# Second-layer keys turned by DMA, maxima over two banks, and a query made one stage earlier

## The chip, the cores and the metric

The kernel runs on one core of a Trainium2 chip. The metric is the device time of one execution in microseconds (us); the runs shown are compared by their median. The engines are TensorE (PE, with its weight loads PEld), VectorE (DVE), ScalarE (ACT), GpSimd (POOL), and the DMA queues, here mostly issued by SyncE (SP).

## The reference

Two layers of gated cross-attention over one sequence of 1024 rows with 128 features and a context of 6404 rows with 128 features, of which a mask removes some. What is computed, cut to its core:

```
# layer 0
q = norm(x) Wq + bq;  k = ctx Wk + bk;  v = ctx Wv + bv        (context as it is)
x = x + tanh(g_xattn[0]) * softmax(q k^T / sqrt(128)) v
x = x + tanh(g_ffn[0]) * gated cell of norm(x)                  (wf, wi, wc, wo with tanh gates)
# layer 1
q = norm(x) Wq + bq;  k, v from norm(ctx), masked
x = x + tanh(g_xattn[1]) * norm(softmax(q k^T / sqrt(128)) v)
x = x + tanh(g_ffn[1]) * (mixture of 32 experts, top 6 in 2 of 4 groups
                          + shared expert + 0.1 * one anchor expert)
```

All in float32 to the outside. The kernel splits operands into a high and a low fp16 half and forms hi x hi + hi x lo + lo x hi.

## The kernel before

The context is held as 51 key tiles of 128 rows (the last has 4 rows), in 13 groups of four (the last of three). The 1024 query rows are two halves of 512. The attention is done in four phases of 51 tiles each, called phase 0 to 3 here: layer 0 for half 0, layer 0 for half 1, layer 1 for half 0, layer 1 for half 1. The weights Wk are folded into the query, so keys are the context itself: `c_key` and `c_val` for layer 0, `h_key` and `h_val` (the normalised context, scaled by 256 and with 256 added through the row constants) for layer 1.

Each engine has its own list of instructions in an order written out by hand; semaphores connect them. `main(ph)` stands once for each engine and loops over the tiles `i`. For each tile TensorE makes scores three tiles ahead (`scores`, lines 1267 to 1269, three matmuls of 512 columns into one of four banks `sco`), then the value products of tile `i` (`pv`, lines 1298 to 1300, twelve matmuls of 128 columns). ScalarE takes the exponential of the scores twice (`exps`, lines 587 and 588: fp16 high half and fp32), and VectorE or GpSimd subtracts the two to the low half (`low_p`, lines 815 and 403); `P0_LOW` lists the tiles of phase 0 that GpSimd takes.

Softmax is shifted by the row maximum, which is known before a phase starts. `max_mm` (line 1232) multiplies the query of the next phase with the high halves of a key group, and VectorE reduces the bank (`max_g`, line 819); there are 52 such pairs in a phase and `mx_plan` says at which tiles. In phase 0 they stand in tiles 6 to 45 and all use bank `b6`; in phases 1 and 2 they start at tile 24 and alternate between `b6` and `b7`. `shift` then forms the shift and, through a diagonal matrix and a matmul with ones, spreads it. For phase 0 itself the maxima are made in the start-up, `first_max` (lines 1198 and 770), between the transposes of the raw context (`turn`, lines 1162 to 1168).

Layer 1's keys and values are prepared in phase 0: VectorE takes the statistics of a tile (`stats`), GpSimd forms the scale and offset (`column`), ScalarE normalises the rows in place (`prep_rows`, line 595) and casts the high half (`prep_split`, line 610), GpSimd subtracts to the low half (`prep_low`, line 398), TensorE transposes both halves of a group through bank `b7` (`turn_h`, line 1312, up to eight transposes), and ScalarE copies the bank to `h_key` (`prep_out`, line 618). A group comes every three tiles.

`query0` makes the layer-0 query of a half in three pieces: transposes of the normalised rows (line 1134), the projection (line 1178) and small matmuls for the constant (lines 1184 and 1185). For half 0 it is in the start-up; for half 1 its pieces stand in tiles 1, 3 and 4 of phase 0, and `marks(1)` and `marks(2)`, which complete the mask, in tiles 1 and 2 on VectorE.

A column of ones (value 256) beside the values gives the sum of the weights with the value products; `averages` (line 841) takes its reciprocal at a phase's end and scales the result. `pv` of the next phase waits for that. After phase 3 come the experts (`moe`). SP loads their weights into `ctx_nat` once GpSimd has cleared the padding, which comes after the last `prep_low`.

## Time and profile before

| | |
|---|---|
| time, median of 3 runs | 537.81 us (537.32 to 538.96) |
| profiled execution | 542.96 us |
| its span, first to last instruction | 541.2 us |
| PE busy | 492.1 us (91%) |
| PEld busy | 326.3 us (60%) |
| DVE busy | 387.3 us (72%) |
| ACT busy | 374.6 us (69%) |
| POOL busy | 218.5 us (40%) |
| mean granted TensorE clock | 0.984 |

The span is that of one profiled execution. Matmuls are pipelined: the time that a row shows for one contains its tail, so the distance from one start to the next says what it costs its engine. A row's number in brackets is idle time ahead of it, with what ended it.

### The profile page before, as it was taken

How to read it: one execution, taken by the hardware profiler on the slowest of the kernel's cores; microseconds unless marked ns; L12 is line 12 of the kernel's file. 1: busy time of each engine (PE TensorE's matmuls, PEld its weight loads, DVE VectorE, ACT ScalarE, POOL GpSimd, SP SyncE). 2: the span in 40 equal slices, each digit the busy share in tenths (PEclk: the TensorE clock that was granted, in tenths of full speed). 3: DMA queues.
4: the chain of work that ended last, by engine and by line, in shares of the span. 5: the costliest groups of instructions: out<-in, count | busy, mean ns of one | idle time of the engine just before them, and what ended most of it. 6: DMA issues, size and time to landing. Idle time of an engine off the chain costs nothing.

```text
span 541.2 us, 11717 instructions
## 1 busy us (share of the span) xinstructions
PE 492.1 (91%) x4680; PEld 326.3 (60%) x4680; DVE 387.3 (72%) x855; ACT 374.6 (69%) x680; POOL 218.5 (40%) x208
## 2 busy tenths in 40 slices
PE   4979999898989999999999999998999997779996
PEld 2646666565656676556666655566667754346664
DVE  4598568774566565996679699768855576997774
ACT  3553589998967785546899856778889945345553
POOL 3898477786761013550100355102000034346554
PEclk9899999998999999999999999999999997999999
DMA  8410000000009000000300000000059400029800
GB/s 293 95 14 1 2 1 1 1 3 0 2 0 188 15 1 0 1 1 2 101 2 1 1 2 2 1 2 1 2 113 215 94 0 2 0 58 207 176 2 21
DMA packets 20679, 21.97 MB, mean 41 GB/s; under 512 B 7980, under 2 KB 13584, under 8 KB 20368
## 3 DMA queue, kind: packets, MB, share of 16 engines
q1 hardware_dynamic: 20192, 20.82, 16.9%
q8 instruction: 37, 0.61, 0.5%
q10 hardware_dynamic: 432, 0.39, 0.3%
q14 instruction: 18, 0.15, 0.1%
HBM read 20.43 MB, written 0.79 MB: 39 GB/s over the span
## 4 chain that ended last, share of the span: by engine, by line
PE 68%; DVE 18%; ACT 5%; POOL 4%; issue 3%; DMA 1%; SPq 0%; POOLq 0%; ACTq 0%; DVEq 0%
PE acc L1298 7%; PE acc L1299 7%; PE acc L1300 7%; PE bk L1232 6%; PE sco L1267 6%; PE sco L1268 6%; PE sco L1269 6%; DVE mx L770 3%; DVE mx L819 3%; DVE p_lo L815 2%; ACT p_hi L587 2%; PE sco L1198 2%; PE sco L1444 2%; PE sco L1445 2%; PE sco L1446 2%
## 5 line engine op out<-in xcount | busy, mean ns | idle before, releaser
L815 DVE TENSOR_TENSOR p_lo<-p_f,p_hi 128x512 f16<-128x512 f32 x132 | 89.2, 691 | 50.6 <-ACT p_f L588 50.2
L819 DVE TENSOR_REDUCE mx<-bk 128x1 f32<-128x512 f32 (+1 forms) x156 | 98.5, 666 | 34.6 <-PE bk L1232 34.2
L403 POOL TENSOR_TENSOR p_lo<-p_f,p_hi 128x512 f16<-128x512 f32 x72 | 83.7, 1165 | 79.1 <-ACT p_f L588 79.1
L436 POOL TENSOR_TENSOR p_lo<-p_f,p_hi 128x512 f16<-128x512 f32 x42 | 48.9, 1164 | 106.4 <-ACT p_hi L663 106.4
L587 ACT ACTIVATE p_hi<-sco,ck 128x512 f16<-128x512 f32 (+1 forms) x102 | 70.8, 694 | 28.1 <-PE sco L1269 25.4
L587 ACT ACTIVATE p_hi<-sco 128x512 f16<-128x512 f32 (+1 forms) x102 | 63.2, 619 | 29.7 <-PE sco L1269 28.5
L1298 PE MATMUL acc<-h_val,p_hi 128*128 128x129 f16 (+1 forms) x408 | 74.5, 220 | 6.9 <-DVE p_lo L815 5.4
L1298 PE MATMUL acc<-c_val,p_hi 128*128 128x129 f16 (+1 forms) x408 | 75.1, 220 | 3.4 <-DVE p_lo L815 1.3
L1299 PE MATMUL acc<-c_val,p_hi 128*128 128x128 f16 (+1 forms) x408 | 75.0, 221 | 0.0
L1300 PE MATMUL acc<-c_val,p_lo 128*128 128x129 f16 (+1 forms) x408 | 74.9, 220 | 0.0
L1299 PE MATMUL acc<-h_val,p_hi 128*128 128x128 f16 (+1 forms) x408 | 74.4, 220 | 0.0
L1300 PE MATMUL acc<-h_val,p_lo 128*128 128x129 f16 (+1 forms) x408 | 74.3, 219 | 0.0
L588 ACT ACTIVATE p_f<-sco,ck 128x512 f32<-128x512 f32 (+1 forms) x102 | 70.4, 690 | 0.0
L588 ACT ACTIVATE p_f<-sco 128x512 f32<-128x512 f32 (+1 forms) x102 | 63.3, 620 | 0.0
L1298 PEld LDWEIGHTS acc<-h_val,p_hi 128*128 128x128 f16 (+1 forms) x408 | 39.5, 97 | 21.8 <-DVE p_lo L815 10.6
L348 POOL TENSOR_TENSOR lnrs<-lnve,mhalf 128x4 f32<-128x4 f32 x10 | 13.4, 1341 | 97.0 <-DVE lnve L714 60.5
L1298 PEld LDWEIGHTS acc<-c_val,p_hi 128*128 128x128 f16 (+1 forms) x408 | 39.7, 97 | 16.1 <-DVE p_lo L815 3.5
L1299 PEld LDWEIGHTS acc<-c_val,p_hi 128*128 128x128 f16 (+1 forms) x408 | 39.9, 98 | 10.7 <-issue 0.6
L1299 PEld LDWEIGHTS acc<-h_val,p_hi 128*128 128x128 f16 (+1 forms) x408 | 39.6, 97 | 9.8
L663 ACT CAST p_hi<-p_f 128x512 f16<-128x512 f32 x42 | 25.8, 613 | 22.7 <-DVE p_f L1100 22.7
L1300 PEld LDWEIGHTS acc<-c_val,p_lo 128*128 128x128 f16 (+1 forms) x408 | 40.3, 99 | 0.0
L1300 PEld LDWEIGHTS acc<-h_val,p_lo 128*128 128x128 f16 (+1 forms) x408 | 40.0, 98 | 0.0
(278 smaller groups left out, 1282.6 us busy)
## 6 DMA issues: line engine op xcount, KB each, us to landing
ctx_nat<-in_ctx_dram SPq DMA_DIRECT2D x2, 1024.0 KB, 9.2
ctx_nat<-cw_rows SPq DMA_DIRECT2D x2, 1024.0 KB, 13.5
h_val<-cw_rows SPq DMA_DIRECT2D x2, 1024.0 KB, 14.2
ctx_nat<-cw_rows SPq DMA_DIRECT2D x2, 512.0 KB, 6.1
c_val<-cw_rows SPq DMA_DIRECT2D x2, 512.0 KB, 18.2
h_val<-cw_rows SPq DMA_DIRECT2D x2, 512.0 KB, 6.3
h_key<-cw_rows SPq DMA_DIRECT2D x2, 512.0 KB, 19.0
c_val<-cw_rows SPq DMA_DIRECT2D x4, 192.0 KB, 17.5
```

The source lines that it names most:

```text
L403: nc.gpsimd.tensor_tensor(p_lo[:, c % GRP, :], p_f[:, c % GRP, :], p_hi[:, c % GRP, :], ALU.subtract).then_inc(sem("p_low_pool"), 1)
L436: nc.gpsimd.tensor_tensor(p_lo[:, s, :], p_f[:, s, :], p_hi[:, s, :], ALU.subtract).then_inc(sem("hid_lo"), 1)
L587: nc.scalar.activation(p_hi[0:n, s, :], sco[0:n, s, :], ACT.Exp, scale=ATT_SCALE / PROD, bias=away)
L588: nc.scalar.activation(p_f[0:n, s, :], sco[0:n, s, :], ACT.Exp, scale=ATT_SCALE / PROD, bias=away).then_inc(sem("exps"), 1)
L815: V.tensor_tensor(p_lo[0:n, s, :], p_f[0:n, s, :], p_hi[0:n, s, :], ALU.subtract).then_inc(sem("p_low"), 1)
L819: V.reduce_max(mx[:, j, g:g + 1], bank[:, 0:n], axis=AX.X).then_inc(sem("mx"), 1)
L1232: T.matmul(bank[:, 0:n], qs[:, (ph + 1) % 2, j * D:(j + 1) * D], keys[:, 0, g * GRP:min(NT, g * GRP + GRP), :].rearrange("p t d -> p (t d) ...
L1267: T.matmul(sco[:, s, :], kk[:, 0, t, :], q_hi[:, h, :], start=bool(L) or c < GRP, stop=False, skip_group_check=True)
L1268: T.matmul(sco[:, s, :], kk[:, 0, t, :], q_lo[:, h, :], start=False, stop=False, skip_group_check=True)
L1298: T.matmul(out, hi, val[:, C_F:C_F + PVW], start=t == 0 and q % 2 == 0, stop=False, skip_group_check=True)
L1299: T.matmul(out[:, 0:D], hi, val[:, C_L:C_L + D], start=False, stop=False, skip_group_check=True)
L1300: last = T.matmul(out, lo, val[:, C_F:C_F + PVW], start=False, stop=t == FULL, skip_group_check=True)
```

## The change

- `h_val` becomes two planes, high and low, without the column of ones. `turn_h`, `prep_out` and the ones are gone. In their place SP issues two DMA transposes for each group, 26 in all, from `h_val` to `h_key`, each of 128 x 512 fp16, as soon as GpSimd has made the group's low half. The first second-layer maximum (phase 1, tile 24) waits for all of them. SP issues them ahead of the loads of the expert weights.
- `averages` for layer 1 sums the 128 value columns and divides by 128 to get the sum of the weights.
- The rows of layer 1's context are normalised ten in nine tiles instead of four in three; the last group's split falls into phase 1. `COL_AT`, `P0_LOW` and `stats_due` are adapted.
- The maxima in phase 0 alternate between `b6` and `b7`, run in tiles 1 to 42 and are ordered by key group, two quarters of the query at a time.
- The layer-0 query of half 1 is made in the start-up: `norm_a` one group earlier, the normalisation by ScalarE, the first two pieces after `first_max(10)` and `first_max(11)`, the third after the last transposes and ahead of the first shift. `marks(1)` moves there, too; `inv_root(1)` moves into GpSimd's loop over the raw context.
- The shift for phase 1 moves two tiles earlier on VectorE and TensorE, the residual addends to tiles 37 and 40.

```diff
-        h_val = sb("h_val", [128, NT, VW], F16)
+        h_val = sb("h_val", [128, 2, NT, D], F16)
-        P0_LOW = [t for t in range(4, 49) if t not in (9, 10, 11, 18, 19, 20, 30, 31, 32)]
-        COL_AT = (8, 17, 29)
+        P0_LOW = [t for t in range(4, 49) if t not in (9, 10, 11, 19, 20, 21, 33, 34, 35) and t % 4 != 2]
+        COL_AT = (8, 18, 32)
-            if ph == 0 and 6 <= i < 46:
-                n = [2 if m > 9 and m % 3 == 0 else 1 for m in range(6, 46)]
-                k = sum(n[:i - 6])
-                return k, [((k + m) % (NG + 1), (k + m) // (NG + 1)) for m in range(n[i - 6])]
+            if ph == 0 and 1 <= i < 43:
+                n = [2 if m % 4 == 3 else 1 for m in range(1, 43)]
+                k = sum(n[:i - 1])
+                return k, [((k + m) % (2 * NG + 2) // 2, (k + m) // (2 * NG + 2) * 2 + (k + m) % 2) for m in range(n[i - 1])]
+        def row_at(t):
+            return 5 + t * 9 // 10
+        def split_at(g):
+            return row_at(span(g)[0] + span(g)[1] - 1) + 1
         def rows_due(i):
-            g, k = divmod(i - 5, 3)
...
+            return [t for t in range(NT) if row_at(t) == i]
+        def split_due(i):
+            return [g for g in range(NG + 1) if split_at(g) == i]
# SP
+            sp.wait_ge(sem("k_lo"), NG)
+            for g in range(NG + 1):
+                t0, n = span(g)
+                sp.wait_ge(sem("prep_split"), g + 1)
+                for half in range(2):
+                    sp.dma_start(h_key[:, half, t0:t0 + n, :], h_val[:, half, t0:t0 + n, :].rearrange("p t d -> p (t d)"),
+                                 transpose=True).then_inc(sem("h_turned"), 16)
             sp.wait_ge(sem("stage_clr"), 1)
# GpSimd
+                if g == 8:
+                    inv_root(1)
...
-            pool.wait_ge(sem("v_lo"), NG - 1)
-            nc.gpsimd.memset(h_val[:, :, C_ONE:C_ONE + 1], SPLIT).then_inc(sem("h_one"), 1)
-            inv_root(1)
# ScalarE, start-up
+                if row == 8:
+                    act.wait_ge(sem("nmr"), 1)
+                    for q in range(QT):
+                        last = nc.scalar.activation(nrm[:, q, :], xres[:, 1, q, :], ACT.Identity, scale=lnrs[:, 1, q:q + 1],
+                                                    bias=nmr[:, q:q + 1])
+                    last.then_inc(sem("n0"), 1)
+                elif row in (10, 12):
+                    query0(1, row // 2 - 5)
# VectorE, averages
+                if ph < 2:
+                    inv = V.reciprocal(inv.unsqueeze(3), sums[:, :, :, D:D + 1])
+                else:
+                    link(V.reduce_sum(inv, sums[:, :, :, 0:D], axis=AX.X))
+                    link(V.tensor_scalar(small[:, 16:20], small[:, 16:20], 1.0 / D, None, ALU.mult))
+                    inv = V.reciprocal(small[:, 16:20], small[:, 16:20])
# TensorE
+                elif g in (10, 11):
+                    pe.wait_ge(sem("any_sb"), 1)
+                    query0(1, g - 10)
...
-                two = ph > 0
-                if c >= 1 + two:
-                    pe.wait_ge(sem("mx"), c - 1 if two else c)
-                bank, n = (bk[c % 2] if two else b6), 512 if g < NG else TAILW
+                if c >= 2:
+                    pe.wait_ge(sem("mx"), c - 1)
+                bank, n = bk[c % 2], 512 if g < NG else TAILW
...
-                        pe.wait_ge(sem("ht_out"), NG + 1)
+                        pe.wait_ge(sem("h_turned"), 32 * (NG + 1))
...
             for u in units(NG + 1):
                 turn(u)
+            query0(1, 2)
             pe.wait_ge(sem("dg"), 1)
             first_shift(0)
```

## Rows read from the trace of the kernel before

**Rows 1.** Sums by stage: from:to us, length, busy of PE, PEld, DVE, ACT, POOL, clock, DMA share, GB/s

```profile
40.00:57.50 17.50, 16.21 (x176) 11.88 (x174) 13.83 (x20) 6.19 (x11) 11.96 (x12) 0.93 0.00 1
61.60:165.00 103.40, 94.15 (x944) 63.15 (x942) 68.17 (x182) 89.31 (x181) 70.82 (x70) 0.98 0.03 7
121.50:128.20 6.70, 4.72 (x32) 2.83 (x30) 2.88 (x5) 5.71 (x12) 4.20 (x6) 0.75 0.00 0
166.00:262.00 96.00, 93.43 (x887) 61.55 (x887) 68.30 (x140) 63.32 (x116) 23.73 (x21) 1.00 0.11 21
```

**Rows 2.** Waits of PE, 61.6 to 165 us: total us, times, longest us

```profile
PE bk L1312 <- POOL h_val L398: 3.6, 2, 2.0
PE bk L1318 <- DVE scr L924: 1.4, 1, 1.4
PE bk L1232 <- DVE mx L819: 1.2, 4, 0.4
```

**Rows 3.** Timeline of PE in phase 0: start us, us, line, op, shapes, count

```profile
104.55 0.61 PE L1312 MATMUL bk<-ident,h_val 128*128 128x128 f16 x8
105.00 0.38 PE L1232 MATMUL bk<-c_key,q_hi 128*128 128x512 f16 x1
105.22 0.38 PE L1267 MATMUL sco<-q_hi,c_key 128*128 128x512 f16 x1
...
105.86 0.22 PE L1298 MATMUL acc<-c_val,p_hi 128*128 128x129 f16 x1
...
106.55 0.38 PE L1232 MATMUL bk<-c_key,q_hi 128*128 128x512 f16 x1
```

**Rows 4.** Timeline of ACT in phase 0, columns as in rows 3

```profile
106.33 0.65 ACT L587 ACTIVATE p_hi<-sco 128x512 f16<-128x512 f32 x1
...
107.30 0.55 ACT L595 ACTIVATE ctx_nat<-ctx_nat,ck 128x128 f32<-128x128 f32 x1
107.68 0.67 ACT L610 CAST h_val<-ctx_nat 128x512 f16<-128x512 f32 x1
108.19 0.66 ACT L587 ACTIVATE p_hi<-sco 128x512 f16<-128x512 f32 x1
...
110.49 0.96 ACT L595 ACTIVATE ctx_nat<-ctx_nat,ck 128x128 f32<-128x128 f32 x2
...
112.15 0.70 ACT L587 ACTIVATE p_hi<-sco 128x512 f16<-128x512 f32 x1
```

**Rows 5.** Timeline of PE: the second query's pieces in phase 0

```profile
63.65 0.61 PE L1134 MATMUL bk<-ident,nrm 128*128 128x128 f32 x4
67.40 1.08 PE L1178 MATMUL bk<-opT,m 128*128 128x512 f32 x2
70.49 0.33 PE L1184 MATMUL bk<-m,opT 128*128 128x1 f32 x2
72.25 0.38 PE L1267 MATMUL sco<-q_hi,c_key 128*128 128x512 f16 x1
```

**Rows 6.** Groups by line on DVE: busy us, mean ns, idle before

```profile
L819 DVE TENSOR_REDUCE mx<-bk 128x1 f32<-128x512 f32 (+1 forms) x156 | 98.5, 666 | 34.6 <-PE bk L1232 34.2
L732 DVE BATCH_NORM_STATS2 kst<-ctx_nat 128x6 f32<-128x128 f32 x51 | 12.5, 280 | 0.0
```

**Rows 7.** Timeline of DVE, PE and ACT where phases 2 and 3 end

```profile
357.90 0.18 DVE L841 RECIPROCAL small<-acc 128x4 f32<-128x4 f32 x1
359.39 0.22 PE L1298 MATMUL acc<-h_val,p_hi 128*128 128x129 f16 x1 [0.78 <-DVE scr L852]
...
434.98 1.50 ACT L669 ACTIVATE scr<-acc,neg,small 128x128 f32<-128x128 f32 x4 [1.05 <-DVE small L841]
```

**Rows 8.** DMA issues: count, KB each, us to landing

```profile
cw_rows<-cw_sb SPq DMA_DIRECT2D x2, 128.0 KB, 2.3
ctx_nat<-in_L_ffn_w_gate_dram SPq DMA_DIRECT2D x1, 0.2 KB, 8.0
```

**Rows 9.** Lines 610 and 1232: ns min/median/max, first and last start us

```profile
L610 ACT CAST h_val<-ctx_nat x13: 539/669/772, 76.6 to 149.9; 128x512 f16<-128x512 f32 x12, 128x384 f16<-128x384 f32 x1
L1232 PEld LDWEIGHTS bk<-h_key,qm x104: 95/96/98, 210.1 to 342.4; 128*128 128x128 f16 x104
```

More of the change, by code:

```diff
@@ L244, in span @@
             return g * GRP, min(GRP, NT - g * GRP)
+        def row_at(t):
+            return 5 + t * 9 // 10
+        def split_at(g):
+            return row_at(span(g)[0] + span(g)[1] - 1) + 1
         def rows_due(i):
-            g, k = divmod(i - 5, 3)
-            if not 0 <= g <= NG:
-                return []
-            t0, n = span(g)
-            return [t for t in range(t0, t0 + n) if (0, 0, 1, 2)[t - t0] == k]
+            return [t for t in range(NT) if row_at(t) == i]
+        def split_due(i):
+            return [g for g in range(NG + 1) if split_at(g) == i]
         def stats_due(i):
-            n = [1 + (m % 2 if m < 8 else m < 15 if m < 17 else m % 4 == 0) for m in range(29)]
+            n = [1 + (m % 2 if m < 8 else m % 5 in (0, 2, 4) if m < 18 else m == 18) for m in range(32)]
             t0 = 8 + sum(n[:i])
@@ L406, in _ @@
             column(0)
-            for t in range(4, 51):
+            for t in range(4, 53):
                 if t in P0_LOW:
@@ L411, in _ @@
                     column(COL_AT.index(t) + 1)
-                if t % 3 == 2 and 0 <= t // 3 - 3 <= NG:
-                    prep_low(t // 3 - 3)
+                for g in split_due(t - 1):
+                    prep_low(g)
             pool.wait_ge(sem("prep_split"), NG + 1)
@@ L1286, in pv @@
                         pe.wait_ge(sem("o_nrm"), ph)
[L1287 to L1288 removed]
+                    if ph == 0:
+                        pe.wait_ge(sem("c_one"), 1)
                 if ph == 0 and t % GRP == 0:
@@ L1293, in pv @@
                         pe.wait_ge(sem("ct_out"), len(UNITS))
-                val = (h_val if ph // 2 else c_val)[0:n, t, :]
+                if ph < 2:
+                    v_hi, v_lo = c_val[0:n, t, C_F:C_F + PVW], c_val[0:n, t, C_L:C_L + D]
+                else:
+                    v_hi, v_lo = h_val[0:n, 0, t, :], h_val[0:n, 1, t, :]
+                w = v_hi.shape[1]
                 for q in range(QT):
-                    out = acc[:, q // 2, q % 2 * PVS:q % 2 * PVS + PVW]
+                    out = acc[:, q // 2, q % 2 * PVS:q % 2 * PVS + w]
                     hi, lo = (p[0:n, s, q * D:(q + 1) * D] for p in (p_hi, p_lo))
-                    T.matmul(out, hi, val[:, C_F:C_F + PVW], start=t == 0 and q % 2 == 0, stop=False, skip_group_check=True)
-                    T.matmul(out[:, 0:D], hi, val[:, C_L:C_L + D], start=False, stop=False, skip_group_check=True)
-                    last = T.matmul(out, lo, val[:, C_F:C_F + PVW], start=False, stop=t == FULL, skip_group_check=True)
+                    T.matmul(out, hi, v_hi, start=t == 0 and q % 2 == 0, stop=False, skip_group_check=True)
+                    T.matmul(out[:, 0:D], hi, v_lo, start=False, stop=False, skip_group_check=True)
+                    last = T.matmul(out, lo, v_hi, start=False, stop=t == FULL, skip_group_check=True)
                 last.then_inc(sem("pv_done"), 1)
-            def turn_h(g):
-                n = min(GRP, NT - g * GRP)
-                pe.wait_ge(sem("prep_split"), g + 1)
-                if g:
-                    pe.wait_ge(sem("ht_out"), g)
-                for half, c0 in ((0, C_F), (1, C_L)):
-                    for j in range(n):
-                        o = half * 512 + j * D
-                        last = T.transpose(b7[:, :].bitcast(F16)[:, o:o + D], h_val[:, g * GRP + j, c0:c0 + D], ident16[:, :])
-                last.then_inc(sem("ht_ps"), 1)
             def shift(ph):
```

110 lines of the change are left out of this document (40 added, 70 removed).

## The prediction

> **What bounds the kernel now.** I read the stage sums first, then the waits of the widest stage, then the timelines inside it. The four attention phases take most of the span, and the first is the odd one. From its first value product at 61.6 us to its last at 165.0 it needs 103.4 us for 51 key tiles, 2.03 us each; TensorE is busy in 94.15 of them and ScalarE in 89.31 [rows 1]. "Busy" there counts overlapping tails of matmuls, so I count TensorE's work by the starts that follow each other. A tile has three score matmuls, 105.22 to 105.86 = 0.64 us, and twelve value matmuls, 105.86 to 106.55 = 0.69 us; a maximum is 105.00 to 105.22 = 0.22 us, and the eight transposes of one key group are 104.55 to 105.00 = 0.45 us [rows 3]. So the phase's work is 51 x 1.33 = 67.8 us of tiles, 52 maxima = 10.8 us (four are half as wide), 12.5 x 0.45 = 5.6 us of transposes, 3.1 us for the second query (below) and 1.6 us for the shift and its three added matmuls (an estimate from matmuls of 0.22 us and two fp32 ones like those of rows 5): 89 us. The other 14.4 us are waiting or a slow clock.
>
> ScalarE is as tight. Between 106.33 and 112.15 it runs without a gap: 5.82 us for three tiles [rows 4], where TensorE's own work for three tiles with four maxima and one group of transposes is 3 x 1.33 + 4 x 0.22 + 0.45 = 5.3 us. In the middle of the phase ScalarE therefore sets the pace, at 1.94 us a tile. TensorE also waits 3.6 us in two pieces for GpSimd's low halves, 1.4 us for the shift's diagonal and 1.2 us for the maxima in plain sight [rows 2]. After the second of the GpSimd waits the granted clock averages 0.75 over 6.7 us: half of that stretch ran at 1.2 GHz instead of 2.4, which cost about 1.7 us of TensorE work [rows 1].
>
> **The change part by part.**
>
> *Keys turned by DMA.* TensorE loses 5.6 us of transposes. ScalarE loses the copy out of the bank: 110.49 to 112.15 is two row updates and that copy, 1.66 us; a row update is 107.30 to 107.68 = 0.38, so the copy is 0.89 us, 13 times = 11.5 us [rows 4]. Both transposes' waits for GpSimd (3.6 us) and the slow clock behind them (1.7 us) go, as nothing on TensorE waits for the low halves in this phase any more. What is late next? ScalarE's new pace: rows are spread ten over nine tiles, so one group falls on 3.6 tiles: 3.6 x 0.97 (the two exponentials, 106.33 to 107.30) + 4 x 0.38 + 0.51 (the split, 107.68 to 108.19) = 5.5 us, 1.54 us a tile [rows 4]. TensorE's new pace with one and a quarter maxima is 1.33 + 0.27 = 1.60. TensorE becomes the bound by a small margin.
>
> *Maxima over two banks, in tiles 1 to 42.* Their count stays 52. The shown wait of 1.2 us [rows 2] goes, with smaller ones that are below what that view names. VectorE gets nine more low halves (GpSimd's list falls from 36 tiles to 27). VectorE is busy 68.17 us in the phase [rows 1]; nine subtractions at about 0.7 us (a reduction of the same width takes 0.67 [rows 6]) bring some 6 us, the query and marks that leave take 2.5 away: 72 us of the new phase, 84%. Only in the first 18 tiles is it dense: 21 maxima, 9 low halves, 28 tile statistics at some 0.36 (0.28 for the first of two operations [rows 6]) and the query's tail make about 29.7 us, 1.65 a tile, 0.05 above TensorE. I charge 1.3 us. GpSimd's list is spaced so that its low half mostly does not stand behind a split's low half; I charge 0.5.
>
> *The query made earlier.* Three pieces leave the phase: 0.44 us of fp32 transposes, 0.91 us of projection (both less than their shown ends, 0.61 and 1.08, which contain the tail), and 70.49 to 72.25 = 1.76 us of small matmuls [rows 5]. Together 3.1 us. The waits around them go as well. But they return ahead of the phase, where TensorE is busy 16.21 of 17.5 us [rows 1]. The last piece stands behind the last transposes and ahead of the first shift matmul, with nothing beside it: 1.8 us in full. The first two stand among the first-layer maxima, where TensorE and VectorE alternate; I count half of their 1.35 us. VectorE gets the mask's second part (three small linked operations, an estimated 0.6 us) and one small product, in a stretch where it idles later: 0.3 us. Sum +2.8 us; bounds +1.8 (only the last piece) and +4.0 (everything). Moving the inverse root ahead makes GpSimd wait in the middle of its first-layer splits; its twelve later key splits are then back to back but end when they do now, because the last two wait for TensorE anyway. Nothing charged; up to 2 us if that is wrong.
>
> *What remains of the phase.* Work 67.8 + 10.8 + 1.6 = 80.2 us. Stalls: 1.3 VectorE, 0.5 GpSimd, 1.0 the shift's diagonal (its place relative to the last maximum is one short tile later than now, so most of its 1.4 stays), 0.5 residual addends on VectorE, 2.5 for the small gaps that every phase shows (the second phase has 96.0 us for 93.43 busy [rows 1]). 86.0 us instead of 103.4: -17.4. Bounds: 82.5 (ScalarE never late, one diagonal wait) and 91 (ScalarE or VectorE at 1.75 a tile).
>
> *The sum of the softmax weights.* The column of ones leaves the second layer's values; the normaliser is now a reduction over 4 x 128 columns, a scaling and the old reciprocal. That puts one 0.67 us reduction [rows 6] and one small linked operation of about 0.2 us ahead of the reciprocal, twice. At the third phase's end TensorE already idles 0.78 us for this chain, at the fourth ScalarE idles 1.05 us for the reciprocal [rows 7], so nothing covers it: 2 x 0.85 = +1.7 us; bounds 0.9 and 1.9. One column fewer in 816 matmuls of 128 is nothing that these rows resolve: 0.
>
> *The 26 DMA transposes.* They must all have landed before the first second-layer maximum, which comes at 210.1 us now [rows 9] and at about 210.1 + 2.8 - 17.4 = 195.5 in the new kernel. The first split is made at 76.6 us now [rows 9], in the new kernel about the same. With d us for each, one after another, they end at about 78 + 26 d, so up to d = 4.5 us they cost nothing: some 40 us of the second phase lie over the last ones. No DMA transpose is in this trace. From below: 128 KB of contiguous rows land in 2.3 us. From above: 1 MB in runs of 256 bytes takes 8.0 us [rows 8]. I take 2.3, the row of the same size; then they are hidden, and the SP queue behind them (the expert weights, wanted a phase later) is too. The Trainium skill has two figures that pull apart. "VectorE: DVE Perf Modes", section "The three transpose paths", gives 1309 ns for a 128 x 128 tile by DMA against 390 ns on TensorE; four of them in a row would be 5.2 us, an estimate from that page, and by it the change would be no gain. "DMA: Bandwidth & Descriptors", section "Latency and other measured facts", gives 261 GB/s, half a microsecond each. No run shown here decides; the rival below has its price from rows.
>
> **Sum.** +2.8 - 17.4 + 1.7 = -12.9 us. The profiled execution took 542.96 us with a span of 541.2, 5 us over the median of 537.81; no row says where that difference lies, so I subtract the same from both: 530.1 for a profiled execution, 524.9 for the median.
>
> **Rivals.**
>
> *The transposes are late (slower).* Mechanism: TensorE stops at the first second-layer maximum until the last has landed, with all engines behind it. It begins to cost at d = 4.5 and has eaten the whole gain at 78 + 26 d = 195.5 + 12.9, d = 5.0. At the middle of my two rows, 5.15 us, they end at 212, 16.4 us late: 524.9 + 16.4 = 541. For it: short runs on the write side are the slow case of rows 8. Against: the DMA engines have nothing else to do in the phase (share 0.03 [rows 1]). The first of the two figures from the Trainium skill ("VectorE: DVE Perf Modes", "The three transpose paths") points this way.
>
> *The phase changes its bound (smaller gain).* ScalarE (1.54), TensorE (1.60) and VectorE (1.65 early) are within 0.1 us. If waits for each other bring the pace to 1.75, the phase takes 91 us and the time is about 530.
>
> *The phase runs at TensorE's work.* 82.5 us and a start-up cost of 1.8: about 520.5.
>
> *It doesn't do what it says.* If ScalarE does not lose its wait for the bank but finds it at the exponentials, only TensorE's 5.6 + 3.1 us and the 5.3 of waits and clock leave, less 4.5 returned: 528.
>
> **How the numbers follow.** My forecast with the last three, which all stay within some 5 us of it, has 0.88: forecast 0.62, changed bound 0.14, TensorE's work 0.07, last 0.05. Late transposes have 0.12, of which about 0.03 end faster than before, 0.02 near no change and 0.07 slower. A measurement of this kernel can't tell less than about 0.3% (1.6 us) from no change. Faster 0.90, same 0.03, slower 0.07. Range 517.5 to 531.5: the phase's bounds (82.5 to 91), the start-up's (+1.8 to +4.0) and some room below.
>
> **What would show it.** Right: TensorE's stage from first to last product of the first phase about 86 us; no wait on low halves for transposes; ScalarE's gaps there short and no long one at the first second-layer maximum; the first product of the first phase near 64.4; the idle time ahead of the fourth phase's first product about 1.6 instead of 0.78. Wrong: a wait of TensorE on a DMA into the second layer's keys; landing times of those DMAs above 4.5 us each with none overlapping; a first phase of over 91 us.

## The result, and the profile after

The changed kernel takes 531.89 us (median of 13 runs, 530.34 to 535.82) where the kernel before, on the same chips, takes 538.92 (13 runs, 536.43 to 540.96). The ratio is 0.9877 with a 95% interval of 0.9855 to 0.9900. It is faster by 7.0 us (1.2%) and not by the 12.9 forecast, and 0.4 us outside the range. Its profiled execution took 532.62 us with a span of 530.8.

First the sums by stage (from:to us, length, busy us of PE, PEld, DVE, ACT and POOL, granted clock, DMA share, GB/s), of the changed kernel, which answer to [rows 1]:

```profile
40.00:57.50 17.50, 14.76 (x166) 11.09 (x162) 16.05 (x15) 7.06 (x14) 17.33 (x18) 0.98 0.01 2
57.50:66.00 8.50, 7.78 (x20) 3.39 (x21) 2.89 (x9) 3.34 (x7) 1.43 (x1) 0.64 0.00 0
65.70:150.30 84.60, 81.45 (x820) 54.30 (x818) 75.52 (x179) 77.68 (x165) 60.66 (x58) 1.00 0.22 39
153.20:246.40 93.20, 92.27 (x880) 61.17 (x880) 65.69 (x130) 60.79 (x112) 23.56 (x20) 1.00 0.15 31
```

The third row is phase 0, first to last value product: 84.6 us for the predicted 86.0, from 103.4. The first two hold what went wrong: in the last part of the start-up POOL is busy in 17.33 of 17.5 us (11.96 before), DVE in 16.05 (13.83 before), PE in less than before, and then the granted clock is 0.64, mostly 1.2 GHz instead of 2.4, just when TensorE makes the first scores of the phase. Before it fell TensorE had stood idle since 55.5 us. TensorE's waits from 57 to 150.3 us, as in [rows 2]:

```profile
PE sco L1250 <- DVE scr L924: 2.7, 1, 2.7
PE acc L1304 <- DVE p_lo L824: 1.2, 2, 0.9
PE bk L1312 <- DVE scr L924: 1.0, 1, 1.0
PE bk L1234 <- DVE mx L828: 0.8, 2, 0.4
```

The two waits for GpSimd's low halves are gone, as intended. A new one is ahead of the phase: 2.7 us for the first shift's diagonal. To place the rest I cut each run where a phase's first value product starts, and phase 3 also where its last tile's products start, so that a line adds up to the span (timeline of PE). The kernel before was profiled twice; e1 is the second time.

| us | start-up | phase 0 | phase 1 | phase 2 | phase 3 | rest |
|---|---|---|---|---|---|---|
| before, as profiled ahead of the change | 61.6 | 105.5 | 94.8 | 97.5 | 74.5 | 107.3 |
| before, e1 | 58.5 | 104.2 | 94.8 | 97.5 | 74.5 | 106.9 |
| changed | 65.7 | 87.6 | 94.8 | 98.2 | 75.8 | 108.8 |
| changed, once more (g2) | 66.6 | 87.8 | 94.8 | 98.2 | 75.8 | 106.9 |
| e2, one wait on GpSimd | 61.6 | 88.4 | 94.8 | 98.2 | 74.1 | 108.9 |
| e3, inverse root later | 64.2 | 87.7 | 96.4 | 98.2 | 75.7 | 108.4 |
| e4, sum of weights left out | 68.1 | 87.5 | 96.2 | 97.2 | 74.1 | 107.5 |
| f1, two waits, last split later | 62.4 | 86.5 | 94.8 | 98.1 | 74.1 | 108.3 |
| f1 once more (h2) | 61.7 | 86.5 | 94.8 | 98.2 | 74.1 | 108.1 |
| f2, the second wait alone | 68.1 | 86.3 | 94.8 | 98.2 | 74.1 | 108.7 |
| f3, one bank | 66.2 | 97.2 | 96.3 | 98.2 | 75.7 | 108.4 |
| f4, all turns late | 67.0 | 87.7 | 94.8 | 98.2 | 75.8 | 106.9 |
| g1, query back in phase 0 | 59.3 | 95.0 | 94.8 | 98.2 | 74.1 | 108.5 |
| h1, the same, root earlier | 59.6 | 91.8 | 94.8 | 98.2 | 74.1 | 108.2 |

Where the clock stays up the phases repeat to about 0.2 us; the start-up and the rest spread by 1 to 3 us between executions of one kernel. Against e1 the change gives 16.7 us in phase 0 and loses 7.2 in the start-up, 0.6 in phase 2, 1.3 in phase 3 and up to 1.9 behind it.

The 75.8 us of phase 3 are the clock. The first 4 us of the phase, in the changed kernel and in e2 (columns as above):

```profile
346.30:350.30 4.00, 4.00 (x31) 3.10 (x32) 2.69 (x6) 1.66 (x3) 0.00 (x0) 0.57 0.00 0
343.10:347.10 4.00, 4.00 (x49) 3.27 (x48) 3.41 (x8) 2.43 (x4) 0.00 (x0) 1.00 0.00 0
```

At a granted clock of 0.57 TensorE starts 31 matmuls where it starts 49 at 1.00, and the phase takes 1.7 us more. It had idled 1.70 us just before. The other phases 3 of 75.7 and 75.8 us show the same fall at their start. In e2, f1, h2, f2, g1 and h1 the clock stayed up behind the same idle time, so what decides it is open. The 96.2 to 96.4 us of phase 1 in e3, e4 and f3 likewise hold a stretch at 1.2 GHz at its start.

**The start-up of the changed kernel.** The timelines (start us, us, engine, line, operation, tiles, shapes, count, in brackets the idle time before and its releaser) of POOL, DVE and PE there:

```profile
31.74 1.04 POOL L361 TENSOR_TENSOR lnrs<-lnve,mhalf 128x4 f32<-128x4 f32 x1 [2.90 <-DVE lnve L718]
...
43.66 13.18 POOL L387 TENSOR_TENSOR c_key<-h_key,c_key 128x512 f16<-128x512 f32 x12
...
49.88 1.31 DVE L774 TENSOR_REDUCE mx<-sco 128x2 f32<-128x520 f32 x2
51.22 0.21 DVE L915 TENSOR_REDUCE small<-mx 128x4 f32<-128x52 f32 x1
51.46 5.40 DVE L920 SCALAR_TENSOR_TENSOR small<-small,cq 128x4 f32<-128x4 f32 x1
...
57.30 0.87 DVE L924 TENSOR_SCALAR scr<-ident,small 128x128 f32<-128x128 f32 x4
...
58.23 2.08 PE L1250 MATMUL sco<-scr,ones 128*128 128x512 f32 x2 [2.75 <-DVE scr L924]
```

L920 works on 128 x 4 numbers, all its operands in SBUF. It took 5.40 us, and it ended at 56.86; GpSimd's run of twelve splits without a gap (also two SBUF inputs each) ended at 56.84. The two reductions on VectorE during the same run took their ordinary 0.65 and 0.21 us. In the kernel before the same instruction took 0.16 us, in a pause in which GpSimd waited 3.02 us for ScalarE's copies of the last keys:

```profile
52.88 1.15 POOL L372 TENSOR_TENSOR c_key<-h_key,c_key 128x512 f16<-128x512 f32 x1 [0.38 <-ACT h_key L482]
...
54.73 0.16 DVE L920 SCALAR_TENSOR_TENSOR small<-small,cq 128x4 f32<-128x4 f32 x1
...
57.05 2.03 POOL L372 TENSOR_TENSOR c_key<-h_key,c_key 128x512 f16<-128x512 f32 x2 [3.02 <-ACT h_key L482]
```

The moved inverse root makes GpSimd wait 2.90 us for its operand (the row at 31.74). Its first key split then starts at 43.66 us instead of 40.15, so the copies are there when it comes to them, the pause is gone, and VectorE's short chain falls into a closed run (run without a gap). The Trainium skill, page "SBUF — State Buffer", section "Who interferes with whom", has the rule: a VectorE instruction with two SBUF inputs contends with a GpSimd instruction that reads SBUF, and a reduction never does. For VectorE's 2-port modes, which a `tensor_scalar` can enter, it says that the one that issues first keeps the shared ports for a whole instruction. These rows agree on which instructions suffer; the length differs from one instruction's worth, since 5.40 us is nearly five of GpSimd's 1.1 us splits.

**The end of phase 0.** The same meeting, smaller, at the second shift, in tile 44 of the changed kernel; this time VectorE's instructions are `tensor_scalar`:

```profile
137.88 2.69 DVE L924 TENSOR_SCALAR scr<-ident,small 128x128 f32<-128x128 f32 x4
137.95 1.24 POOL L414 TENSOR_TENSOR p_lo<-p_f,p_hi 128x512 f16<-128x512 f32 x1 [0.53 <-ACT p_f L607]
139.15 1.15 POOL L409 TENSOR_TENSOR h_val<-ctx_nat,h_val 128x512 f16<-128x512 f32 x1
140.63 1.12 PE L1312 MATMUL bk<-scr,ones 128*128 128x512 f32 x2 [0.98 <-DVE scr L924]
```

The four diagonal blocks took 2.69 us instead of 0.87 (57.30 above). By the starts of the value products the tile took 3.44 us, its neighbours 1.32. Of the difference 0.98 us is the wait for the diagonal; most of the rest is the shift's own matmuls.

**The turned keys and the sum of weights.** The line that issues the transposes (ns min/median/max, first and last start us), its landing times, the group of second-layer maxima that waits for them, and the chain at the end of phase 2, all of the changed kernel:

```profile
L306 SPq DMA_TRANSPOSE h_key<-h_val x26: 1179/1267/1932, 83.5 to 152.0; - x26
DMA to landing us min/median/max: 2.3/2.5/4.8
L1234 PEld LDWEIGHTS bk<-h_key,qm x104: 95/96/98, 196.2 to 328.3; 128*128 128x128 f16 x104
...
343.83 0.69 DVE L846 TENSOR_REDUCE small<-acc 128x4 f32<-128x512 f32 x1
344.56 0.17 DVE L847 TENSOR_SCALAR small<-small 128x4 f32<-128x4 f32 x1
344.76 0.18 DVE L848 RECIPROCAL small<-small 128x4 f32<-128x4 f32 x1
...
346.25 0.22 PE L1304 MATMUL acc<-h_val,p_hi 128*128 128x128 f16 x1 [1.70 <-DVE scr L858]
```

The last transpose is issued at 152.0, and none took more than 4.8 us to land; the first maximum that needs one comes at 196.2, forecast at 195.5, with no wait. TensorE's idle time ahead of phase 3 is 1.70 us (forecast 1.6, before 0.78 [rows 7]).

### The profile page after: what moved, and what is told of

It reads as the page before. It is cut to its first block, busy times and chain, and to the rows that moved or that the text cites. A ratio compares the mean times of both kernels' runs of the same rounds, so it can differ in the third digit from the quotient of the medians.

```text
span 530.8 us, 11519 instructions
## 1 busy us (share of the span) xinstructions
PE 482.9 (91%) x4578; PEld 319.1 (60%) x4578; DVE 402.2 (76%) x865; ACT 366.5 (69%) x671; POOL 209.7 (40%) x198
## 4 chain that ended last, share of the span: by engine, by line
PE 61%; DVE 27%; ACT 6%; issue 3%; POOL 2%; DMA 1%; POOLq 0%; ACTq 0%; DVEq 0%
PE acc L1304 6%; PE acc L1306 6%; PE acc L1305 6%; PE bk L1234 6%; PE sco L1271 5%; PE sco L1269 5%; PE sco L1270 5%; DVE p_lo L824 4%; DVE mx L774 4%; DVE mx L828 4%; ACT p_hi L606 2%; PE sco L1434 2%; PE sco L1433 2%; PE sco L1435 2%; PE bk L1445 1%
## 5 line engine op out<-in xcount | busy, mean ns | idle before, releaser
L824 DVE TENSOR_TENSOR p_lo<-p_f,p_hi 128x512 f16<-128x512 f32 x141 | 101.6, 735 | 51.9 <-ACT p_f L607 51.4
L828 DVE TENSOR_REDUCE mx<-bk 128x1 f32<-128x512 f32 (+1 forms) x156 | 96.9, 661 | 12.6 <-PE bk L1234 12.4
L414 POOL TENSOR_TENSOR p_lo<-p_f,p_hi 128x512 f16<-128x512 f32 x63 | 75.8, 1206 | 71.3 <-ACT p_f L607 71.2
L447 POOL TENSOR_TENSOR p_lo<-p_f,p_hi 128x512 f16<-128x512 f32 x42 | 48.9, 1166 | 107.5 <-ACT p_hi L667 107.5
L606 ACT ACTIVATE p_hi<-sco 128x512 f16<-128x512 f32 (+1 forms) x102 | 60.9, 597 | 41.1 <-PE sco L1271 31.7
L1304 PE MATMUL acc<-h_val,p_hi 128*128 128x128 f16 (+1 forms) x408 | 74.1, 220 | 8.1 <-DVE p_lo L824 5.6
L1305 PE MATMUL acc<-c_val,p_hi 128*128 128x128 f16 (+1 forms) x408 | 74.5, 220 | 0.0
L1305 PE MATMUL acc<-h_val,p_hi 128*128 128x128 f16 (+1 forms) x408 | 74.0, 220 | 0.0
L1306 PE MATMUL acc<-h_val,p_lo 128*128 128x128 f16 (+1 forms) x408 | 74.0, 220 | 0.0
L607 ACT ACTIVATE p_f<-sco 128x512 f32<-128x512 f32 (+1 forms) x102 | 60.7, 595 | 0.0
L361 POOL TENSOR_TENSOR lnrs<-lnve,mhalf 128x4 f32<-128x4 f32 x10 | 12.9, 1290 | 98.2 <-DVE lnve L718 61.8
```

The source lines that it names most:

```text
L414: nc.gpsimd.tensor_tensor(p_lo[:, c % GRP, :], p_f[:, c % GRP, :], p_hi[:, c % GRP, :], ALU.subtract).then_inc(sem("p_low_pool"), 1)
L447: nc.gpsimd.tensor_tensor(p_lo[:, s, :], p_f[:, s, :], p_hi[:, s, :], ALU.subtract).then_inc(sem("hid_lo"), 1)
L606: nc.scalar.activation(p_hi[0:n, s, :], sco[0:n, s, :], ACT.Exp, scale=ATT_SCALE / PROD, bias=away)
L607: nc.scalar.activation(p_f[0:n, s, :], sco[0:n, s, :], ACT.Exp, scale=ATT_SCALE / PROD, bias=away).then_inc(sem("exps"), 1)
L824: V.tensor_tensor(p_lo[0:n, s, :], p_f[0:n, s, :], p_hi[0:n, s, :], ALU.subtract).then_inc(sem("p_low"), 1)
L828: V.reduce_max(mx[:, j, g:g + 1], bank[:, 0:n], axis=AX.X).then_inc(sem("mx"), 1)
```

## The experiments

Theory A: the missing gain is VectorE's small instructions held by closed runs of GpSimd, in the start-up and at the second shift. Against it stood chance between executions (the two profiles of the kernel before differ by 3.1 us in the start-up), the inverse root itself, the DMA transposes, and the sum of weights.

**e1_before_again**, the kernel before, unchanged.

> The kernel before, unchanged, profiled once more. Theory A (the profiled execution behind the prediction was a slow one, and the 4 to 5 us that it lay over the median were in the same waits that the change removes): this profile has a span of about 537 us, and phase 0 from its first to its last value product takes 99 to 100 us instead of 103.4, with the other stages unchanged within 1 us. Theory B (the surplus lies elsewhere, so the comparison of the two profiles is fair for phase 0): phase 0 takes 103 us again and another stage is shorter by some 4 us.

538.22 us, span 536.4, nearer to theory B. Start-up 58.5 and phase 0 104.2, against 61.6 and 105.5 in the profile that the prediction used. There the granted clock was 0.93 from 40 to 57.5 us [rows 1]; here it was 1.00:

```profile
40.00:57.50 17.50, 16.27 (x159) 10.51 (x159) 12.86 (x21) 7.68 (x15) 14.80 (x15) 1.00 0.00 1
```

Start-up and phase 0 together hold 4.3 of the 4.7 us between the two executions. About 1.2 us of what was booked in phase 0 is not lost in every execution: the clock of 0.75 behind the second wait [rows 1] does not occur here.

**e2_pool_waits**

```
             for g in range(1, NG + 1):        # GpSimd, key splits
                 t0, n = span(g)
+                if g == 7:
+                    pool.wait_ge(sem("dg"), 1)
```

> The changed kernel with one wait added on GpSimd: from the seventh of its twelve first-layer key splits on it waits until VectorE has made the diagonal of the first shift (dg). Nothing is left out. Theory A (the 5.4 us that a VectorE operation on 4 columns took at 51.5 us is a wait for the SBUF access that GpSimd's unbroken run of splits holds; it delays the first shift and lets the clock fall): the operation takes 0.16 us, the diagonal is there by about 53.5 us, TensorE does not wait for it, the first value product comes 4 to 6 us earlier (at about 60 to 61.5 us), and the time is 4 to 6 us under the changed kernel's: about 526. Theory B (the operation was long for another reason, or the splits that now come later are missed in phase 0): first product at 65 to 66 us, time 531 to 533 or more.

527.20 us (525.76 to 529.59), ratio 0.9772 (0.9724 to 0.9820): 4.7 us under the changed kernel. GpSimd makes six splits, waits for the diagonal, makes six more:

```profile
45.15 6.74 POOL L389 TENSOR_TENSOR c_key<-h_key,c_key 128x512 f16<-128x512 f32 x6
52.95 0.16 DVE L922 SCALAR_TENSOR_TENSOR small<-small,cq 128x4 f32<-128x4 f32 x1
53.54 0.87 DVE L926 TENSOR_SCALAR scr<-ident,small 128x128 f32<-128x128 f32 x4
54.50 6.93 POOL L389 TENSOR_TENSOR c_key<-h_key,c_key 128x512 f16<-128x512 f32 x6 [2.61 <-DVE scr L926]
59.09 2.89 DVE L826 TENSOR_TENSOR p_lo<-p_f,p_hi 128x512 f16<-128x512 f32 x2 [4.67 <-ACT p_f L609]
```

The instruction is back at 0.16 us, TensorE no longer waits for the diagonal (it is ready at 54.4, while TensorE still has work until past 56), the clock does not fall there, and the start-up is 61.6 us. Nothing but the wait was edited, and it makes the kernel 4.7 us faster. Over all runs the six profiles with the long instruction (the changed kernel twice, e4, f2, f3, f4) have start-ups of 65.7 to 68.1 us and a fall of the clock at their end, the three with the wait (e2, f1, h2) 61.6 to 62.4 and none. Theory A stands for the start-up.

The wait moved part of the meeting: the second six splits now run beside phase 0's first two low halves on VectorE, which take 2.89 us together where two alone take 1.4 (last row), and phase 0 is 0.9 us longer, all of it in its first tile, where TensorE waits 0.8 us for what VectorE makes next (`cq`, the constant of the second half's query). Of the 4.8 us between the two profiles the start-up gives 4.1 and phase 3, where the clock happened to stay up, 1.7. Note that these two low halves each waited for one split at most, in a run as closed as the one that held the small instruction to its end.

**e3_root_later**

```
-                if g == 8:
+                if g == 10:
                     inv_root(1)
```

> The changed kernel with GpSimd's second inverse root at key group 10 of its loop instead of 8, so that it does not stand 2.9 us waiting for VectorE. Theory A (GpSimd's run of key splits ends 2.9 us earlier, at about 54 us, and the VectorE operation is held until then): that operation takes about 2.5 us instead of 5.4, the diagonal is ready at about 55, close to when TensorE is done with its own work (55.3), and the time falls by 2.5 to 4 us, to 528 to 529.5. Theory B (GpSimd's timing is not what holds it): no change within 1 us, 531 to 533.

534.66 us (530.86 to 536.53), ratio 0.9899 (0.9850 to 0.9948): no gain, where 2.5 to 4 us were expected. GpSimd no longer waits for the root's operand, and its pause is back, with L920 at 0.16 us in it. So the root's wait is what had closed it:

```profile
55.54 0.16 DVE L920 SCALAR_TENSOR_TENSOR small<-small,cq 128x4 f32<-128x4 f32 x1
57.85 2.03 POOL L387 TENSOR_TENSOR c_key<-h_key,c_key 128x512 f16<-128x512 f32 x2 [2.30 <-ACT h_key L493]
```

But other small instructions of VectorE now lie beside GpSimd's. Its timeline of DVE:

```profile
33.72 0.85 DVE L718 TENSOR_SCALAR lnve<-lnmv 128x4 f32<-128x4 f32 x1
...
39.37 1.22 DVE L762 TENSOR_SCALAR ck<-ck,small 128x51 f32<-128x51 f32 x1
...
42.90 0.77 DVE L800 SCALAR_TENSOR_TENSOR nmr<-lnmv,lnrs 128x4 f32<-128x4 f32 x1
```

and the same lines in the changed kernel:

```profile
31.50 0.17 DVE L718 TENSOR_SCALAR lnve<-lnmv 128x4 f32<-128x4 f32 x1
...
36.47 0.42 DVE L762 TENSOR_SCALAR ck<-ck,small 128x51 f32<-128x51 f32 x1
...
39.20 0.15 DVE L800 SCALAR_TENSOR_TENSOR nmr<-lnmv,lnrs 128x4 f32<-128x4 f32 x1
```

The hold moved rather than went: these three take 2.1 us more, and the first-layer maxima, on which everything behind depends, end at 55.3 us, where in e2 they end at 52.7. That the one brings all of the other is not shown. The start-up is 64.2 us. Part of the expected gain is also lost to phase 1, 96.4 us with a lower clock in it. The root's place is thus one way among several to get into the collision; the run does not say which place is best.

**e4_no_sum.** The division in phases 2 and 3 uses one column of the accumulator as it is; the sum over the columns and its scaling are left out.

```
-                    link(V.reduce_sum(inv, sums[:, :, :, 0:D], axis=AX.X))
-                    link(V.tensor_scalar(small[:, 16:20], ...))
-                    inv = V.reciprocal(small[:, 16:20], small[:, 16:20])
+                    inv = V.reciprocal(inv.unsqueeze(3), sums[:, :, :, 0:1])
```

> The changed kernel without the reduction over the value columns and the scaling by 1/128 in the second layer's normaliser (it takes the reciprocal of one value column instead, so the second layer's averages are scaled wrongly). Theory A (the two operations stand uncovered on the path at the ends of phases 2 and 3, 0.85 to 0.95 us each): 1.7 to 1.9 us faster than the changed kernel, about 530. Theory B (at the end of phase 3 the experts' first products cover it): 0.9 us faster, about 531.

529.15 us (527.34 to 532.54), ratio 0.9815 (0.9766 to 0.9865), 2.7 under the changed kernel. The traces say more than the medians. Phase 2 falls from 98.2 to 97.2 us. Behind phase 3 the first transposes of the result start 2.65 us after the last tile's products instead of 3.58, and TensorE's wait there is shorter, in the changed kernel and in e4:

```profile
425.60 0.66 PE L1134 MATMUL bk<-ident,scr 128*128 128x128 f32 x4 [1.34 <-ACT scr L673]
425.88 0.66 PE L1132 MATMUL bk<-ident,scr 128*128 128x128 f32 x4 [0.41 <-ACT scr L673]
```

That is 0.93 us at each end, 1.9 in all, as theory A said. The distance behind phase 3 repeats to 0.02 us in every profile (3.57 or 3.58 with the sum, 2.65 to 2.67 without), and so does the idle time ahead of phase 3 (1.70 with, 0.78 without). The profiled execution of e4 is no faster than the changed kernel's (532.48 against 532.62 us): its start-up is longer and phase 1 holds a low clock. What the medians show beyond 1.9 us is not the sum's own work.

**f1_both_waits and f2_shift_wait**

```
+                if g == 7:                    # f1 only
+                    pool.wait_ge(sem("dg"), 1)
...
             for t in range(4, 53):            # f1: 4 to 57, last split three tiles later
+                if t == 45:
+                    pool.wait_ge(sem("dg"), 2)
```

> The changed kernel with three edits on GpSimd's order: in the start-up its eighth group of splits waits for the shift's first diagonal (as in e2_pool_waits), at tile 45 of the first phase its list waits for the second diagonal, and the last group's split moves three tiles later. Theory A (VectorE's instructions with two SBUF operands are held while GpSimd runs back to back): start-up 61.6 us as in e2, and the first phase's tiles 44 and 50, 3.4 and 3.6 us in the changed kernel, come back to about 2.0 and 2.8, so about 2 us less than e2's 527.2 us: 524.5 to 525.5, ratio to the kernel before about 0.973. The normaliser's wait at the diagonal's TensorE matmul is then under 0.5 us. Rival B (the phase's end is set by TensorE and ScalarE, and VectorE's long instructions there lie beside other work): 527 to 528, tile 44 is short but the first score tile of the next phase waits as before.

> The changed kernel with one wait more: at tile 45 of the first phase GpSimd's list waits for the second diagonal. Nothing of the start-up is touched. Theory A: tile 44 of the phase falls from 3.4 to about 2.2 us, phase about 1 us shorter, time about 531 us or 1 to 1.5 under the changed kernel's 531.9; the start-up's hold of 5.4 us is still there, since it hangs on GpSimd's order there alone. Rival B (the start-up's hold has another cause that varies from program to program, such as the placing of code): the long instruction of 5.4 us in the start-up may be gone, and then the time is about 527.

f2: 531.22 us (527.90 to 532.02), ratio 0.9826 (0.9789 to 0.9862). Tile 44 falls from 3.44 to 2.25 us and phase 0 from 87.6 to 86.3, as theory A said. The start-up's instruction takes 5.39 us as in every kernel with that part of the order (5.38 to 5.40 in the changed kernel twice, e4, f2, f3 and f4), so it is no chance. The timed gain, 0.7 us, is under what these runs resolve. f1: 525.79 us (524.34 to 526.01), ratio 0.9741 (0.9713 to 0.9770), and 524.68 (522.63 to 526.02), ratio 0.9726 (0.9680 to 0.9772) when run again (h2). Phase 0 is 86.5 us, 1.9 under e2: 1.2 in tile 44, which is the wait, and 0.7 in the last tile (3.61 to 2.89), which f2 does not have and which goes with the later split. There TensorE waits 1.8 us for the averages in the changed kernel, 1.1 in f1 and 1.0 in the kernel before. At the second shift of f1:

```profile
133.94 1.04 DVE L924 SCALAR_TENSOR_TENSOR small<-small,cq 128x4 f32<-128x4 f32 x1
135.41 0.87 DVE L928 TENSOR_SCALAR scr<-ident,small 128x128 f32<-128x128 f32 x4
136.36 1.16 POOL L416 TENSOR_TENSOR p_lo<-p_f,p_hi 128x512 f16<-128x512 f32 x1 [1.41 <-DVE scr L928]
137.03 1.07 PE L1316 MATMUL bk<-scr,ones 128*128 128x512 f32 x2
```

The diagonal is made at its ordinary speed and TensorE does not wait for it. The 128 x 4 instruction ahead of it still takes 1.04 us. This kernel is the fastest of the study: some 14 us under the kernel before.

**f3_one_bank**: phase 0's maxima go to one bank again, otherwise the changed kernel.

```
-                        max_g(k, *todo[0], bk[k % 2], ...)
+                        max_g(k, *todo[0], b6, ...)
```

The tile's second maximum and TensorE's side are changed alike: TensorE waits for one reduction more before it writes.

> The changed kernel with the first phase's maxima back on one bank: everything else, their tiles and their order included, stays. If the second bank is worth what the prediction gave it (the 1.2 us of waits that the view of waits names, and smaller ones), the phase is 1 to 3 us longer: 87.6 becomes 88.6 to 90.6 and the time 533 to 535 us. Rival: with transposes gone TensorE's pairs of maxima come so close that one bank makes it wait each time for a reduction of 0.67 us; 10 tiles with two maxima and 32 with one, up to 0.5 us each: phase over 95 us, time 540 or more. Other rival: TensorE orders its maxima far enough apart, and nothing changes (within 0.5 us).

543.70 us (539.65 to 546.03), ratio 1.0065 (1.0026 to 1.0105): the first rival was right, the changed kernel with one bank is slightly slower than before. Phase 0 takes 97.2 us, 9.6 more. The ten tiles with two maxima hold 8.7 of it (2.2 to 3.7 us each, with two banks 1.8 to 2.4), and the tiles right behind them 2.7, of which other tiles give 1.7 back; most others, with one maximum, take 1.54 to 1.58 us in both kernels. Its TensorE waits, 66 to 160.5 us:

```profile
PE bk L1234 <- DVE mx L828: 6.7, 11, 1.8
PE bk L1312 <- DVE scr L924: 1.0, 1, 1.0
```

**f4_turns_late**: all transposes wait for the last split.

```
-                sp.wait_ge(sem("prep_split"), g + 1)
+                sp.wait_ge(sem("prep_split"), NG + 1)
```

> The changed kernel with all 26 DMA transposes issued only after the last split of the second layer's keys (about 150 us) and not group by group through the first phase. The prediction's step: at some 1.3 us of SP time each, the spacing in which the trace of the changed kernel shows them behind each other, they end at about 150 + 26 x 1.3 + 2.5 = 186 us, ten before the first second-layer maximum at about 196; no wait, time 532 us, ratio 0.988, within 1 us of the changed kernel, and the first phase no shorter. Rival C (the transposes disturb the first phase by their traffic into SBUF): the first phase gets shorter by over 0.5 us and the second longer. Rival D (back to back each costs 2.5 us or more, the landing time, not the issue): they end at 215 us or later, TensorE waits about 20 us at the first second-layer maximum, time about 550.

532.15 us (531.06 to 533.01), ratio 0.9864 (0.9831 to 0.9896), as the changed kernel. Back to back:

```profile
L306 SPq DMA_TRANSPOSE h_key<-h_val x26: 1251/1267/1958, 152.4 to 186.7; - x26
DMA to landing us min/median/max: 2.5/2.5/4.3
L1234 PEld LDWEIGHTS bk<-h_key,qm x104: 95/96/98, 197.7 to 329.8; 128*128 128x128 f16 x104
```

26 in 34.3 us, 1.37 us from one to the next; by the median each lands 2.5 us after its issue, so they overlap, and TensorE does not wait. Phase 0 is 87.7 us with none of them before its last 2.4 us and 87.6 with all; phase 1 is 94.8 us with nearly all of them and with none: they disturb neither. The page "SBUF — State Buffer", same section of the Trainium skill, says that DMA never contends with a compute engine, and these two phases agree.

**g1_query_back and h1_query_back2**: f1 with the second half's query made in phase 0 again (its pieces and their waits put back as in the kernel before, maxima in tiles 6 to 42). In g1 the inverse root stands behind the splits; in h1:

```
                 if g == 7:
+                    inv_root(1)
                     pool.wait_ge(sem("dg"), 1)
```

> f1_both_waits with one part of the change taken back: the second half's first-layer query is made in the first tiles of the first phase again, as in the kernel before, with its inverse root behind GpSimd's splits; the 52 maxima lie in tiles 6 to 42 over two banks instead of 1 to 42. By the prediction's sizes the query costs 3.1 us of TensorE work in the phase and 2.8 us ahead of it, so moving it is worth almost nothing by itself: start-up 58.5 to 59.5 us instead of 62.4, phase 89 to 90 instead of 86.5, time within 1 us of f1's 525.8. Rival E (in the phase it costs more than its work, since its pieces wait for ScalarE and VectorE in turn and hold up the maxima): phase over 92 us, time 529 or more. Rival F (TensorE has room beside ScalarE's pace in those tiles): phase 88 or less, time under 524, and the move was a loss.

> g1_query_back with its one flaw mended: there VectorE waited 2.5 us for the second query's inverse root, which stood behind six splits that themselves waited for the diagonal. Here GpSimd makes the root ahead of that wait; the rest is g1. If that wait is all that made g1 slow (rival F or the prediction's sizes), the phase falls from 95.0 to about 90 us and the time to 525 to 526, level with f1_both_waits, so that moving the query is worth nothing. Rival E (the pieces of the query wait for each other in turn in tiles 1 to 5 whatever GpSimd does): the phase falls by 2 to 2.5 us, to 92.5 or 93, time 527 to 528, and the early query is worth 1 to 2 us.

g1 took 529.50 us (527.90 to 532.51), ratio 0.9804 (0.9755 to 0.9853), with a phase 0 of 95.0 us. It is no clean test. TensorE waited 2.1 us for the normalised input, and VectorE for the root, which GpSimd made behind six splits that had waited for the diagonal:

```profile
53.92 7.38 POOL L387 TENSOR_TENSOR c_key<-h_key,c_key 128x512 f16<-128x512 f32 x6 [7.01 <-DVE scr L919]
61.27 1.04 POOL L361 TENSOR_TENSOR lnrs<-lnve,mhalf 128x4 f32<-128x4 f32 x1
62.34 1.12 DVE L721 TENSOR_SCALAR nrm<-xres,lnmv,lnrs 128x128 f32<-128x128 f32 x4 [2.50 <-POOL lnrs L361]
```

h1 took 528.06 us (525.79 to 529.17), ratio 0.9788 (0.9746 to 0.9830), beside h2 at 524.68. Start-up 59.6 against 61.7, phase 0 91.8 against 86.5: the early query costs 2.1 us and gives 5.3, so it is worth 3.2 us by the stages and 3.4 by the medians. In the early tiles 1 to 5, where the pieces stand, the phase loses 4.1 us; the rest is behind them, where the maxima are denser. Rival E was right in kind (the pieces wait for one another in tiles 1 to 5: 12.2 us by the starts, 8.1 in f1) and said 1 to 2 us, too little. Rival F is out: with the root earlier the phase is still 5.3 us longer.

**g2_after_again and h2_both_waits_again**

> The changed kernel once more, beside g1 on the same chip: 531.9 us as before (530.3 to 535.8), with VectorE's instruction of 5.4 us in the start-up there again, stages 87.6, 94.8 and 98.2 us within 0.2 each. If the instruction is short in this execution, the hold is a matter of chance and not of GpSimd's order.

> f1_both_waits once more, beside h1 on the same chip: 525.8 us (524.3 to 526.0) as before, so that the two differ by what the place of the query is worth.

g2: 531.39 us (530.98 to 531.77), ratio 0.9830 (0.9767 to 0.9893); the instruction took 5.38 us, the stages stand in the table. h2 is told with f1, its median 1.1 us lower than expected.

## Why the prediction missed

It was wrong in size: -12.9 us was forecast, -7.0 came, and the time lay just outside its range.

**The step that failed** is a sentence of the start-up: moving the inverse root makes GpSimd wait, but its later splits "are then back to back but end when they do now", and nothing was charged. Its own reserve of 2 us was also too small. The splits did become back to back, and that was the damage. What they closed was the pause in which VectorE made the shift's diagonal. e3 takes the root's wait away and has the pause back. The sum looked at when GpSimd would end, and not at what another engine did in its pauses. The forecast for the start-up was +2.8 us; against e1 it was +7.2, and +3.1 in e2, where the run is opened. The held instruction costs the start-up 4.1 us between these two profiles, about 5 between the means of six and of three, and the kernel 4.7 us by the medians. Part of it is waiting (2.75 us) and part the scores behind it at a clock of 0.64.

**The second shift's diagonal** was right in size and not in its reason. The sum had 1.0 us of waiting, because of the place of the shift; the wait was 0.98. But f1 and f2, with the shift in the same place, have none: it was the second meeting with GpSimd. Phase 0 came out at 84.6 us from first to last product, 1.4 better than forecast, with this wait in it; against e1's 102.1 that is a gain of 17.5 for the 17.4 forecast. Left out was the wait for the averages behind the last product, which grew by 0.8 us with the last split beside it. The 0.5 us for GpSimd and 1.3 for VectorE are not resolved one by one. The slow clock, valued at 1.7 us, was in one of two executions of the kernel before, which differ by 1.2 us there.

**How phase 0's gain is made up** was seen worse than its sum. The second bank was valued at the 1.2 us of its wait in [rows 2] with some smaller ones; f3 puts it at 9.6 us in the new kernel. In the kernel before most tiles with two maxima took 2.1 us on one bank and the mean tile 2.03, so a short wait was all that showed. At the new pace one bank still serves a tile with one maximum, but two maxima with VectorE's reductions and tile statistics between them no longer fit. The query was valued at 3.1 us of work in the phase; h1 shows 5.3, as waits go too. The two cannot be added: each was measured with the others in place. ScalarE's part was right: its busy time in the phase fell from 89.31 to 77.68 us, 11.6 for the 11.5 reckoned.

**The sum of the weights** was +1.7 us with bounds of 0.9 and 1.9. The idle time ahead of phase 3 came about as forecast, 1.70 us, and e4 gives 1.9 us in all. What the sum did not have is the clock: in five of eleven profiles with the sum of the weights in them it fell behind that idle time and cost another 1.7 us.

**The DMA step was right.** First needed at 196.2 (forecast 195.5), hidden, 1.37 us each back to back against a limit of 4.5; the 2.3 us taken from [rows 8] was near the landing time of 2.5, but landings overlap. The rival with late transposes (541 us) falls, and with it the reading as four tiles in a row of the 1309 ns from the Trainium skill ("VectorE: DVE Perf Modes", "The three transpose paths"): one instruction turned four tiles in about the time of one by that figure. "The phase changes its bound" (about 530) and "It doesn't do what it says" (528) were near by their times and wrong in their mechanisms: the phase took 84.6 us and not 91, and ScalarE's copy and its waits are gone.

**The account.** By the medians the forecast was 5.9 us too good; e2 returns 4.7 of it, and f1 1.4 more, which the second wait and the later split share (1.2 and 0.7 us of the phase). By the stages, between the profiles of e1 and of the changed kernel (538.22 and 532.62 us), it was 7.3 us too good: 4.4 in the start-up, 0.7 in phase 0 (the wait behind its last product) and 2.2 behind it, most of it the fall of the clock in phase 3. Without the two collisions the kernel is 13.3 and 14.3 us under the kernel before (f1, h2), about what was forecast. That is in part luck: f1 also moves a split, a meeting with GpSimd at phase 0's start remains in it, and the bank and the query were worth other sums than reckoned.

**What stays open.** Why the small instruction is held for nearly five of GpSimd's instructions, to within 0.02 us of the end of the run in all six profiles, while low halves in phase 0 take at most 1.68 us (0.69 without GpSimd), so wait for one at most, even beside the closed run of e2. And why the clock falls at the start of phase 3 in some executions and not in others.

## What to carry to other kernels

When an instruction is moved onto GpSimd or a wait is added there, look at its pauses as well as at its end: list VectorE's instructions with two SBUF operands, and its `tensor_scalar` from SBUF to SBUF, that lie in them now, and ask what each costs if the pause closes. Where such an instruction stands on the path, let GpSimd wait for its result; GpSimd had room, and the wait paid 4.7 us. Then look where the delayed run lies, since it can meet the next instructions. A resource's wait in a profile prices it at the present pace, so before a second bank is valued by it, work out whether one bank still fits at the new pace in the densest tiles.

## What the hardware showed

- A 128 x 4 VectorE instruction with its operands in SBUF took 5.38 to 5.40 us beside a closed run of GpSimd subtractions, in six profiles, and 0.16 us in a pause. Reductions beside the same run kept their time. 128 x 512 subtractions beside a closed run (e2) took 2.89 us for two, 0.69 each without.
- VectorE's four diagonal blocks took 2.69 us beside GpSimd and 0.87 without.
- A DMA transpose of 128 x 512 fp16 lands 2.5 us after its issue by the median (2.3 to 4.8), and 26 from one queue follow each other every 1.37 us, without any change in the time of the compute engines' phase.
- With TensorE's granted clock at 0.57, behind 1.70 us of idle time, 31 matmuls started in 4 us where 49 did at 1.00.
